# One block in place of three, scatters issued in another order, and the last stage's memory shared out as four, three and two buffers

**Trace summary.** How to read it: one execution, slowest core, us unless ns; L and a number is a source line. 1 busy time by engine, 2 the same in 40 slices (tenths; PEclk the granted TensorE clock), 3 DMA queues, 4 the chain that set the end, 5 groups by cost and what they waited for, 6 DMA issues and landing times. The chain is left out here.

```text
span 1204.2 us, 32574 instructions
## 1 busy us (share of the span) xinstructions
PE 952.3 (79%) x11601; PEld 562.9 (47%) x11601; DVE 839.8 (70%) x2582; ACT 708.1 (59%) x1540; POOL 575.4 (48%) x621
## 2 busy tenths in 40 slices
PE   6739999999999899998999877898848888786000
PEld 3423444454444444444443365676636666565000
DVE  1879887878898688886886064766837787787323
ACT  3730676766657466575666667787837687686000
POOL 5111000000047720467305377773777787777775
PEclk9975899999999899998998999999969899999555
DMA  4691133343314432145432188898958888898121
GB/s 143 226 308 54 70 111 111 120 137 119 109 44 166 175 135 96 57 153 183 138 122 90 63 219 222 281 316 268 317 163 267 282 287 286 276 301 272 54 61 53
DMA packets 152826, 206.34 MB, mean 171 GB/s; under 512 B 44790, under 2 KB 76252, under 8 KB 152668
## 3 DMA queue, kind: packets, MB, share of 16 engines
q1 hardware_dynamic: 132680, 164.75, 41.6%
q0 software_dynamic: 17792, 37.78, 10.4%
q10 hardware_dynamic: 2196, 1.75, 0.5%
HBM read 89.64 MB, written 114.30 MB: 169 GB/s over the span
## 5 line engine op out<-in xcount | busy, mean ns | idle before, releaser
L1287 DVE TENSOR_REDUCE top<-ps_top 128x1 f32<-128x512 f32 (+1 forms) x512 | 305.8, 650 | 59.2 <-PE ps_top L1398 40.9
L1234 ACT ACTIVATE prob<-ps_s 128x512 f32<-128x512 f32 (+1 forms) x512 | 261.6, 576 | 134.8 <-PE ps_s L1420 48.6
L654 POOL DMA_INDIRECT expert_in<-x_ring,idx x256 | 253.2, 989 | 146.3 <-issue 75.7
L1730 POOL DMA_INDIRECT rows<-expert_in,idx x256 | 255.9, 1000 | 92.8 <-issue 74.8
L1398 PE MATMUL ps_top<-k,q 56*128 56x512 bf16 (+3 forms) x768 | 233.6, 350 | 28.0 <-DVEq L1368 16.5
L1862 DVE TENSOR_SCALAR late<-w_all 128x192 f32 x954 | 198.8, 276 | 66.7 <-issue 45.4
L1416 PE MATMUL ps_s<-q,k 56*128 56x512 bf16 (+3 forms) x768 | 212.9, 338 | 6.6 <-ACT prob L1234 3.6
L1433 PE MATMUL ps_o<-prob,v_now 128*32 128x512 f32 (+3 forms) x1536 | 170.2, 516 | 3.6 <-ACT prob L1234 3.1
L1172 POOL COPY v_now<-v_all 128x288 f32<-128x288 f32 x14 | 6.0, 429 | 271.2 <-PE ps_o L1433 271.2
L2031 PE MATMUL bank<-late 128*64 128x64 f32 x2304 | 102.5, 233 | 36.2 <-DVE late L1862 32.0
L1416 PEld LDWEIGHTS ps_s<-q,k 56*128 56x128 bf16 x768 | 64.3, 94 | 142.5 <-ACT prob L1234 58.7
(11 more groups left out here) (228 smaller groups left out, 1464.8 us busy)
## 6 DMA issues: line engine op xcount, KB each, us to landing
expert_in<-zeros SPq DMA_DIRECT2D x16, 2304.0 KB, 11.0
xg<-expert_in SPq DMA_DIRECT2D x144, 256.0 KB
expert_in<-y SPq DMA_DIRECT2D x144, 256.0 KB
q<-q_split SPq DMA_DIRECT2D x32, 224.0 KB
k<-k_split SPq DMA_DIRECT2D x32, 224.0 KB
expert_in<-x_ring,idx POOLq DMA_INDIRECT x256
rows<-expert_in,idx POOLq DMA_INDIRECT x256
q_split<-part SPq DMA_DIRECT2D x8, 384.0 KB, 3.9
```

What stands on the lines that cost most here:

```text
L654: pool.indirect_dma_start(m.xs[c // CPB], bass.IndirectOffsetOnAxis(ap=m.idx[:, t, k:k + 1], axis=0), m.x1_ring[:, c % (2 * CPB), t % CT, ...
L1234: act.activation(prob[:, slot + heads[0], 0:n], bank[:, 0:n], ACT.Exp).then_inc(prob_ready, 1)
L1287: nc.vector.reduce_max(top[:, heads[0], cols[0]:cols[0] + 1], scored, AX.X).then_inc(top_taken, 1)
L1730: pool.indirect_dma_start(rows[t % 3][:, k, :], None, m.ys[t // KT], bass.IndirectOffsetOnAxis(ap=m.idx[:, t, k:k + 1], axis=0)).then_inc( ...
```

**Starting point.**

| what | value |
|---|---|
| time, median of three runs | 1210.85 us |
| the profiled execution: its own time, its span | 1205.97 us, 1204.2 us |
| busy share of TensorE, VectorE, ScalarE, GpSimd | 79%, 70%, 59%, 48% |
| 256 scatters on GpSimd (line 654) | 253.2 us busy, 75.7 us of issue before them |
| 256 gathers on GpSimd (line 1730) | 255.9 us busy, 74.8 us of issue before them |
| 954 weight copies on VectorE (line 1862) | 198.8 us, 276 ns each |
| share of line 1730 in the chain that ended last | 11% |
| granted TensorE clock, mean of the span | 0.905 of full speed |

**Computes.**

```python
x = layernorm(x + attention(x, Wk, Wq, Wv, Wo, bo, kln_g, kln_b, qln_g, qln_b))
# router: the 8 experts of a token and their weights
probs = sigmoid(x @ router_w.T + expert_bias)
top_w, top_idx = top_k(probs, 8)
top_w = 2.5 * top_w / (sum(top_w) + 1e-9)
# expert e: 128 -> 64 -> 128, for the tokens that chose it
routed = sum over the 8 experts e: top_w * silu(x @ w_gate[e].T) @ w_down[e].T
shared = silu(x @ w_gate_shared.T) @ w_down_shared.T
x = layernorm(x + routed + shared)
```

**Change tried.** The three blocks become one, and where a stage used to be closed by the end of its block, TensorE, ScalarE and GpSimd wait for the semaphores of the stage before. Two tensors of `project` and one of `attend` change their places in memory. More scatters are issued in the last unit of the attention (all of its slots in place of eight), fewer in the first unit of each batch, and the 16 scatters that stood ahead of the gathers of tile 3 are issued with the others. The memory of the last stage, 6656 columns, holds four buffers of gathered rows (three before), three of inputs (four before) and two of results (three before); the buffers in which the expert weights arrive move with them.

```diff
--- before.py
+++ after.py
@@ -96,6 +97,8 @@
 
         passed = sem("passed")
 
+        block = ctx.enter_context(nc.Block())
+
         qk_dram = [dram(f"{s}_split", [EMB * SLOTS, TOK], BF16) for s in "qk"]
 
...
                     cst, wT, rwT, sgT, sdT, bo_row, eb_row, gb, v_all, q6, k6, qk_dram, marks)
             route = Route(nc, passed, moe, cst, wT, rwT, bo_row, eb_row, o_ring, x)
-            attend(nc, sem, passed, loads, qk_stored, cst, v_all, q6, k6, o_ring, route, weights, marks)
-
-        finish(nc, sem, passed, cst, sgT, sdT, o_ring, moe, route, weights, out)
-
-
-def project(nc, asb, sem, loads, x, weights, bo, gains, rw, eb, wgs, wds, consts,
+            attended = attend(nc, block, sem, passed, loads, projected, cst, v_all, q6, k6, o_ring, route, weights, marks)
+
+        finish(nc, block, sem, passed, attended, cst, sgT, sdT, o_ring, moe, route, weights, out)
+
+
+def project(nc, block, asb, sem, loads, x, weights, bo, gains, rw, eb, wgs, wds, consts,
             cst, wT, rwT, sgT, sdT, bo_row, eb_row, gb, v_all, q6, k6, qk_dram, marks):
...
             return ctx.enter_context(nc.psum_tensor(name, shape, dt))
 
+
+        part = [sb(f"part{k}", [P, 2, PARTS, CH], BF16) for k in range(2)]
...
-        part = [sb(f"part{k}", [P, 2, PARTS, CH], BF16) for k in range(2)]
-        guard = sb("guard", [P, 2, CH], BF16)
         eps = sb("eps", [P, 1])
...
@@ -206,8 +210,6 @@
             for c in range(CHUNKS, CHUNKS + 2):
                 step(None, chunk(c - 1), chunk(c - 2))
 
-        block = ctx.enter_context(nc.Block())
-
         @block.sync
         def _(sp):
             def store(b, k, kinds=2):
@@ -422,7 +424,21 @@
             pe.wait_ge(w_kept, KEPT)
             staggered(pe, step)
 
-    return [(part_stored[k], 16 * STORES * (BATCH + 1)) for k in range(CPB)]
+    stored = [(part_stored[k], 16 * STORES * (BATCH + 1)) for k in range(CPB)]
+    return Projected(stored, (guard_stored, 16 * 2 * CHUNKS), (qn_ready, QK_FREE + CHUNKS), (v_kept, FREE + CHUNKS),
+                     (part3_ready, FREE + CHUNKS))
+
+
+@dataclass
+class Projected:
+
+
+
+    stored: list
+    guards: tuple
+    qk_taken: tuple
+    v_taken: tuple
+    done: tuple
...
@@ -554,9 +570,9 @@
 
     def __init__(self, sem, sb, wg, wd):
         self.wg, self.wd = wg, wd
-        self.xg, self.y, self.rows = sb("xg", [P, 4 * CH]), sb("y", [P, 3 * CH]), sb("rows", [P, 3 * TOPK * P])
+        self.xg, self.y, self.rows = sb("xg", [P, 3 * CH]), sb("y", [P, 2 * CH]), sb("rows", [P, 4 * TOPK * P])
         size = CT * P + (self.LOADED + 1) * INTER
-        parts = [self.rows[:, 0:size], self.rows[:, size:2 * size], self.xg[:, 0:size], self.y[:, 0:size]]
+        parts = [self.rows[:, n * size:(n + 1) * size] for n in range(3)] + [self.xg[:, 0:size]]
         self.g_nat = [one[:, 0:CT * P].rearrange("p (n h) -> p n h", h=P) for one in parts]
         self.d_nat = [one[:, CT * P:] for one in parts]
         self.loaded = [sem(f"wn_loaded{n}") for n in range(self.BUFS)]
@@ -961,8 +977,8 @@
         def ps(name, shape, dt=F32):
             return ctx.enter_context(nc.psum_tensor(name, shape, dt))
 
+        prob = sb("prob", [P, PROBS, CH])
         v_now = [sb(f"v_now{n}", [P, KT, (GH - 1) * VW + VPAD]) for n in range(2)]
-        prob = sb("prob", [P, PROBS, CH])
         oT = [sb(f"oT{n}", [P, CH]) for n in range(CPB)]
         top = sb("top", [P, GH, KT + KT // 2])
         top_all = sb("top_all", [P, KT, GH])
@@ -1087,7 +1103,7 @@
         for b in range(1, BATCH):
             for g in range(GROUPS):
 
-                for k in K_SCATTER[:8] if (b, g) == (BATCH - 1, GROUPS - 1) else K_SCATTER:
+                for k in K_SCATTER if g else (*K_SCATTER[:3], *K_SCATTER[7:]):
                     chunks = CPB if g == 3 else sum(k > rows_at[c] + 1 for c in range(CPB)) if g == 2 else 0
                     if n < CT * TOPK * (CPB * (b - 1) + chunks):
                         scatter_at[b, g, k] = n
@@ -1147,7 +1161,7 @@
             put_guard(0, 0)
 
             sp.wait_ge(zeros_ready, 1)
-            for stored, count in qk_stored:
+            for stored, count in projected.stored:
                 sp.wait_ge(stored, count)
             for b in range(BATCH):
                 batch(b, b == BATCH - 1)
@@ -1157,6 +1171,7 @@
 
         @block.gpsimd
         def _(pool):
+            pool.wait_ge(*projected.done)
             for n in range(2):
                 pool.memset(v_now[n][:, :, :], 0.0).then_inc(v_staged, 1)
@@ -1269,6 +1284,10 @@
                             exponentials(u + 1, k)
                     keep_o(u, 1)
 
+            act.wait_ge(*projected.done)
+            for stored, count in projected.stored:
+                act.wait_ge(stored, count)
+            act.wait_ge(*projected.guards)
             for half in range(2):
                 keep_guard(0, half)
@@ -1495,6 +1514,9 @@
                         if through[m] - 1 + VALUES_AT >= NE:
                             add_values(g, u, m)
 
+            pe.wait_ge(marks.made, marks.MADE)
+            pe.wait_ge(*projected.qk_taken)
+            pe.wait_ge(*projected.v_taken)
             for n in range(NB):
                 score_block(0, 0, 0, n)
@@ -1507,6 +1529,9 @@
             turn_o(1)
 
 
+    return o_scaled, 2 * UNITS
+
+
 def apart(eng, passed):
 
 
@@ -1546,9 +1571,9 @@
         w_upper = w_flat[:, INTER:INTER + (EXPERTS + 1) * W].rearrange("p (e w) -> p e w", w=W)
         GATE_AT, DOWN_AT = (0, P), (INTER, 0)
         xg_all, y_all, rows_all = weights.xg, weights.y, weights.rows
-        xg = [xg_all[:, s * CH:(s + 1) * CH].rearrange("p (a e) -> p a e", e=P) for s in range(4)]
-        y = [y_all[:, s * CH:(s + 1) * CH].rearrange("p (a e) -> p a e", e=P) for s in range(3)]
-        rows = [rows_all[:, s * TOPK * P:(s + 1) * TOPK * P].rearrange("p (k e) -> p k e", e=P) for s in range(3)]
+        xg = [xg_all[:, s * CH:(s + 1) * CH].rearrange("p (a e) -> p a e", e=P) for s in range(3)]
+        y = [y_all[:, s * CH:(s + 1) * CH].rearrange("p (a e) -> p a e", e=P) for s in range(2)]
+        rows = [rows_all[:, s * TOPK * P:(s + 1) * TOPK * P].rearrange("p (k e) -> p k e", e=P) for s in range(4)]
 
         W_EXP, W_STEPS, W_LOADS = weights.TURNED, weights.STEPS, weights.LOADS
@@ -1610,7 +1635,7 @@
         own_made = sem("own_made")
         y_stored = [sem(f"y_stored{n}") for n in range(Y)]
 
-        rows_loaded = [sem(f"rows_loaded{n}") for n in range(3)]
+        rows_loaded = [sem(f"rows_loaded{n}") for n in range(4)]
         own_loaded = [sem(f"own_loaded{n}") for n in range(2 * CPB)]
         summed = sem("summed")
         stats2_made = sem("stats2_made")
@@ -1622,8 +1647,6 @@
 
 
         PIECES = 5
-
-        LEFT = 16
         pieces_at = [[] for _ in range(NS + 30)]
         for at in range((TILES - KT) * PIECES):
@@ -1724,11 +1745,11 @@
         @block.gpsimd
         def _(pool):
             def gather(t):
-                if t >= 3:
-                    pool.wait_ge(summed, 9 * t - 19)
+                if t >= 4:
+                    pool.wait_ge(summed, 9 * t - 28)
                 for k in range(TOPK):
-                    pool.indirect_dma_start(rows[t % 3][:, k, :], None, m.ys[t // KT], bass.IndirectOffsetOnAxis(ap=m.idx[:, t, k:k + 1], axis=0)
-                                            ).then_inc(rows_loaded[t % 3], 16)
+                    pool.indirect_dma_start(rows[t % 4][:, k, :], None, m.ys[t // KT], bass.IndirectOffsetOnAxis(ap=m.idx[:, t, k:k + 1], axis=0)
+                                            ).then_inc(rows_loaded[t % 4], 16)
 
             def take_root2(c):
                 pool.wait_ge(mv2_ready, c + 1)
@@ -1742,7 +1763,7 @@
             for n in range(route.scatters + 3, route.scatters + 6):
                 route.scatter(pool, n)
             route.take_root(pool, C[1])
-            for n in range(route.scatters + 6, TILES * TOPK - LEFT):
+            for n in range(route.scatters + 6, TILES * TOPK):
                 route.scatter(pool, n)
             pool.wait_ge(w_turned, W_STEPS + 1)
             for t in range(TILES):
@@ -1753,9 +1774,6 @@
                     last = pool.value_load(m.te_int[COUNT_ROW:COUNT_ROW + 1, b, 0:1], min_val=STEPS_B * b + 3, max_val=STEPS_B * (b + 1) + 4)
                     pool.wait_ge(y_made, last)
                     apart(pool, passed)
-                if t == 3:
-                    for n in range(TILES * TOPK - LEFT, TILES * TOPK):
-                        route.scatter(pool, n)
                 gather(t)
                 if t % CT == 2 and t > CT:
@@ -1794,6 +1812,9 @@
                     done = act.copy(w_st[n % WST][:, q, :], w_upper[:, bass.ds(e, 1), :].rearrange("p o w -> p (o w)"))
                 done.then_inc(staged_too, 1)
 
+            act.wait_ge(*attended)
+            for b in range(BATCH):
+                act.wait_ge(m.cleared[b], 16 * (GROUPS + 1))
             act.copy(w_all[:, EXPERTS, 0:INTER], sgT[:, :])
             keep_w_to(0, 2)
```

(20 more changed lines are left out.)

**After the run.** The edit cost 3.1% of the run time.

The changed kernel takes 1247.73 us, the median of four runs, against 1210.71 us of the kernel before: a ratio of 1.031 (95% interval 1.027 to 1.036). It is slower by about 37 us, and outside the range that was forecast. The profile after is of the slowest of its executions, 1264.07 us with a span of 1262.3 us, where the others took 1243.19 to 1252.71 us; so its lengths are somewhat too large, and the experiments are compared by their medians.

A forecast was written before the change was run, and what follows sets the result against it. The last stage was taken to set the end: its expert steps, then GpSimd alone gathering the last batch's rows. Sum: 1210.9 - 16 - 8 - 4 + 20 = 1203 us, range 1178 to 1228 us.

The forecast's parts named there:

- The hole in the middle of the gathers: Last stage: GpSimd issues 16 held-back scatters amid its gathers, while VectorE waits for rows; moving them takes back 16 us.
- The block ends: At the two block ends: without them, units start on the work they depend on; estimated gain 8 us together.
- The earlier end of the gathers: Last batch: a fourth gather buffer lets its gathers start close to the last step needed; estimated gain 4 us.
- The longer step: Last stage: three input buffers leave loads less time to land; 0.13 us a step, about 20 us for 152 steps.
- The result buffers: Last stage: two must be stored within two steps; three almost never held ScalarE up (0.4 us); cost inside the 20.
- The other side of the forecast: Last stage: loads keep landing in 4.7 us, about 2.6 us a step, 45 us over the stage, kernel about 1228 us.

**Why the prediction missed.**

I forecast 1203 us: 16 us gained by moving the held-back scatters, 8 by removing two block ends and 4 by a fourth buffer for gathered rows, and 20 us lost to longer steps. The kernel took 1247.7 us against 1210.7. The main cause is the step from four to three input buffers in the last stage. In the changed kernel with the old memory of the last stage put back (four input buffers, three for results, three for gathered rows), the time was 1178.9 us; with only three of those four input buffers used, and nothing else changed, it was 1257.5 us. TensorE's waits for loads were 28.0 us before, 104.4 us in the changed kernel and 106.4 us in the run with three input buffers.

**The hole in the middle of the gathers, 16 us: right.** The kernel before held 16 scatters back and issued them among its gathers, VectorE stood waiting for rows behind them, and TensorE worked 4.5 us of the 20 from 880 us on. With the scatters issued ahead of the gathers and nothing else changed the kernel took 1189.2 us against 1208.1 in the same job, 18.9 us less.

**The block ends, 8 us: about right in size, not measured alone.** The changed kernel with the old memory took 1178.9 us, 10.3 us below the one whose scatters alone were moved. That is the blocks' part together with the attention's new scatter slots, which no run tells apart, and the two figures come from two jobs. In the traces its first expert step begins at 742.2 us against 748.2 before, so 6 of the 10 us are there when the last stage's steps start.

**The earlier end of the gathers, 4 us: not shown.** From the turn of the last step to the end the kernel before took 1204.2 - 1103.2 = 101.0 us, the changed one 1262.3 - 1165.4 = 96.9 us, which looks like the 4 us. But the same stretch was 94.7 us in the changed kernel with the old memory and three input buffers used, and 98.4 us with all four; both have three row buffers. Kernels with four row buffers took 94.3 to 96.9 us and those with three 94.7 to 101.0 us, so no part of it can be put down to the fourth.

**The longer step, 20 us: the step that failed; it was 69 us** (1247.7 - 1178.9, from two jobs in which the kernel before took 1210.7 and 1207.8 us, so up to 3 us may lie between the jobs). I saw that the loads would lose lead, and then charged only 0.13 us a step, on the ground that with fewer transfers in flight each would land sooner. They did, by about 0.5 us: 4.02 us on average with three input buffers against 4.54 with four. But the steps wait for the slow ones: the seven loads on the chain from 895 to 950 us of the changed kernel took 3.92 to 5.17 us, 4.57 on average, where I had gone by one of 4.67 us. The loop behind this could have been closed before the result. SyncE issues in one fixed order, so a load waits for a store, which waits for a copy, which waits for three groups of matmuls. The lap is the load plus 3.0 us and is shared by as many steps as there are input buffers. With four, 4 x 2.16 - 3.0 = 5.6 us were there for a load of 4.5; with three, the loads on the chain give (4.57 + 3.0) / 3 = 2.52 us a step. Measured, away from the batch starts, were 2.16 us with four, and with three 2.59 us in the changed kernel and 2.57 where the input buffers alone were cut. That is 130 distances and 54 to 57 us in the traces. The average load of 4.02 us would give only 2.34 us; how much of the rest is the spread of the loads, and how much the slower matmuls behind a wait, is not shown. With the same three buffers, and SyncE issuing a load ahead of the older store, these steps took 2.27 us and the kernel 1220.0 us: it was mainly the loop, not the traffic. Traffic had fallen, from 287 to 229 GB/s over the steps.

The Trainium skill bears on the load's time. Its page "DMA: Bandwidth & Descriptors", section "Anatomy of one DMA", puts a transfer issued from GpSimd at a fixed 2.0 us and, on top, its bytes at 436 GB/s. For the 256 KB of a step's inputs the estimate by that page is 2.6 us. The trace comes near this only in its fastest loads: at 955.13 us in the changed kernel such a load from SyncE took 2.77 us, with the DMA engines 0.71 busy, and at 913.65 us, with them 0.93 busy, it took 5.17 us. On average the loads took 4.0 us with three input buffers and 4.5 with four, and that decides: with 2.6 us a lap would have been 5.6 us, 1.9 us a step, and three buffers enough. The same page's section "Latency and other measured facts" says that HBM's access latency grows under load, and the averages point the same way (4.54 us at a DMA share of 0.89, 4.02 at 0.73), though no run here separates it from waiting in the queues.

**What I missed altogether: the steps of the tokens' own rows.** VectorE adds these rows to the result two steps after they were turned, and only then may their buffer be loaded again. With four buffers one step lies between; with three the next step needs that load, and whole laps stand bare, two in each batch, 5.5 to 7.7 us each. Five distances at the start of each of the four batches, 20 in all, went from 55.7 us with the old memory to 85.0 us in the changed kernel and to 87.8 us with the input buffers alone cut: some 29 to 32 us in the traces. Where three input buffers were the only cut, the 150 distances together grew by 86 us and the kernel's time by 78.6; the difference lies before the first turn and behind the last. TensorE fell back in clock behind these waits, which lengthens the part of the lap that is not the load: over the steps the granted clock was 0.88 of full speed (0.89 with the input buffers alone cut) against 0.96 with four, and four turns took 1.11 us at the lower of the two levels (granted 0.50) against 0.66 at the upper (granted 1.00).

**The result buffers: a wait table misread.** I had put the loss of the third result buffer inside the 20 us. ScalarE had waited 0.4 us in 150 for a store, and I took that for proof that the buffer was spare. With four input buffers and only the third result buffer unused the kernel took 1202.1 us, not 1178.9: 23 us. The small wait said that the buffers there were enough, and nothing of how many fewer would be. In the changed kernel this cost does not come on top of the loads' loop: with three result buffers and three for inputs the kernel took 1257.5 us, no less than the changed kernel's 1247.7.

**The other side of the forecast**, loads that keep landing in 4.7 us, was the nearer one: it gave 2.6 us a step, as measured away from the batch starts. But it was priced against 2.3 us, at 45 us. The 2.3 held the hole that the scatters made; the steps without it took 2.16 us. And what the batch starts lose was not in the 2.6. It came to 69 us, and the gains, 29 us measured with the old memory where 16 + 8 were forecast, could not make up for it.

**What to carry to other kernels.**

Before a buffer is taken from a pipeline, follow one load round its loop in the chain of waits: time to land, plus all that has to happen before the queue issues the next one, divided by the number of buffers, against the step as it is now. Take the slow loads for the time to land, not the average. Include what stands ahead of the load in an in-order queue, and look separately at the steps whose buffer is held longest. Where the loop is too long, moving the load ahead of a store that it does not depend on can give back part of what a buffer would. And a change of several parts should be timed part by part: here the single block and the new places of the scatters gained 29 us together, and the new memory hid it.

**What the runs showed of the hardware.**

A load of 256 KB, issued by SyncE, took from 2.5 to 5.6 us to land in one and the same stage of the changed kernel. The average was 4.54 us where the DMA engines were 0.89 busy and 4.02 us where they were 0.73 busy (four and three input buffers). GpSimd issues a gather or scatter of 128 rows every 1.25 us (about 0.94 busy and 0.3 of issue) whether the DMA engines are busy or not: in the kernel before it was busy for 15.12 of 20 us both from 780 us, at a DMA share of 0.94, and from 880 us, at 0.33. In the tail it sets the end by itself: 94 to 101 us from the last step's turn on, in all these kernels.
